# Two rounds of expert layers: indirect transfers of the first experts without a bound on their indices

**Trace summary.** One profiled execution on the slowest core, in us unless ns is written; L12 is line 12 of the kernel. 1 busy time (PEld: TensorE's weight loads), 2 busy tenths in 40 slices (PEclk: granted clock), 3 DMA queues, 4 the chain that ended last, 5 costly groups with the idle time before them and its releaser, 6 DMA issues. The chain is left out here.

```text
span 1975.1 us, 29720 instructions
## 1 busy us (share of the span) xinstructions
PE 1752.3 (89%) x10292; PEld 1052.6 (53%) x10299; DVE 1008.6 (51%) x2638; ACT 889.1 (45%) x1684; POOL 787.5 (40%) x772
## 2 busy tenths in 40 slices
PE   5799999999837989468999999999955999999997
PEld 3456655665526877333344444443332666766675
DVE  4566666677455444218777777777520122122211
ACT  4476666665602222144777777766731111111110
POOL 3221567766615787522123124211123234333323
PEclk8899999999958999879999999999977999999999
DMA  6554565533307888544332433231132133333314
GB/s 153 164 179 128 164 168 154 171 108 111 116 32 188 175 170 170 88 124 146 98 118 85 127 118 102 89 114 61 51 98 92 25 84 87 81 81 86 71 31 132
DMA packets 210324, 223.98 MB, mean 113 GB/s; under 512 B 40048, under 2 KB 200818, under 8 KB 209511
## 3 DMA queue, kind: packets, MB, share of 16 engines
q1 hardware_dynamic: 176490, 177.54, 30.2%
q0 software_dynamic: 33408, 44.69, 11.9%
q10 hardware_dynamic: 288, 0.00, 0.0%
HBM read 156.14 MB, written 87.06 MB: 123 GB/s over the span
## 5 line engine op out<-in xcount | busy, mean ns | idle before, releaser
L991 DVE TENSOR_REDUCE nmx<-mxb 128x1 f32<-128x512 f32 (+2 forms) x866 | 502.4, 609 | 251.4 <-PE mxb L733 129.5
L828 ACT ACTIVATE pt<-stb 128x512 f32<-128x512 f32 x832 | 474.2, 600 | 248.8 <-PE stb L752 123.3
L730 PE MATMUL mxb<-kst,qst 96*128 96x512 bf16 (+2 forms) x986 | 317.2, 343 | 19.5 <-DVE nmx L991 15.8
L749 PE MATMUL stb<-qst,kst 99*128 99x512 bf16 (+4 forms) x1024 | 327.7, 343 | 7.3 <-DMA qst<-m3T 4.5
L765 PE MATMUL ob<-pt,va 128*32 128x512 f32 (+3 forms) x2048 | 218.7, 522 | 2.5 <-ACT pt L828 1.7
L749 PEld LDWEIGHTS stb<-qst,kst 102*128 102x128 bf16 (+1 forms) x1024 | 99.6, 99 | 214.8 <-ACT pt L828 131.6
L1348 POOL DMA_INDIRECT slots<-number,place x192 | 189.1, 985 | 58.6 <-issue 58.5
L1318 POOL TENSOR_TENSOR qk<-qk,parts 128x512 f32<-128x512 f32 x60 | 68.4, 1162 | 323.1 <-ACT qk L867 208.4
L1883 POOL DMA_INDIRECT x_after_l<-e_y,e_token x56 | 87.2, 1557 | 243.0 <-DVE e_y L1848 229.6
L730 PEld LDWEIGHTS mxb<-kst,qst 99*128 99x128 bf16 (+1 forms) x986 | 96.6, 98 | 119.8 <-DVE nmx L991 60.0
L1638 POOL DMA_INDIRECT x_after_l<-e_y,token x64 | 103.9, 1624 | 47.6 <-DMA x_after_l<-e_y,token 20.0
(11 more groups left out here) (274 smaller groups left out, 2938.7 us busy)
## 6 DMA issues: line engine op xcount, KB each, us to landing
kst<-qk_parts SPq DMA_DIRECT2D x384, 64.0 KB, 2.3
qst<-qk_parts SPq DMA_DIRECT2D x384, 64.0 KB, 2.3
qk_parts<-parts SPq DMA_DIRECT2D x14, 1536.0 KB, 6.5
rows<-rows SPq DMA_DIRECT2D x15, 1060.0 KB
crow<-in_ctx SPq DMA_DIRECT2D x16, 512.0 KB, 3.9
x_after_l<-xres SPq DMA_DIRECT2D x16, 512.0 KB, 3.3
e_gu_nat<-in_L_ffn_gate_up_proj SPq DMA_DIRECT2D x64, 128.0 KB
qst<-in_L_ffn_w SPq DMA_DIRECT2D x8, 1024.0 KB, 7.1
```

What stands on the lines that cost most here:

```text
L730: last = pe.matmul(out, qst[par][0:rows_used, h, qt * P:(qt + 1) * P], kst[par][0:rows_used, h, 0:nk], start=True, stop=not causal)
L749: last = pe.matmul(bank[:, to:to + S - q_from(kt)], kst[par][0:ROWS, h, kt * P:(kt + 1) * P], qst[par][0:ROWS, h, q_from(kt):S], start=Tru ...
L828: act.activation(pt[:, slot(b, u), q0:S], stb[no % N_ST][:, q0:S], ACT.Exp, scale=SCALE).then_inc(s["st_free"], 1)
L991: last = dve.tensor_reduce(nmx[:, qt, h:h + 1], got[:, at:at + k_to(qt)], AX.X, ALU.max, negate=True)
```

**Timings so far.**

- median of 3 runs: 1976.51 us (1975.58 to 1977.41)
- profiled execution: 1977.09 us, span of its records 1975.1 us
- mean granted TensorE clock: 0.952 of full speed
- TensorE matmul busy: 1752.3 us (89%)
- VectorE busy: 1008.6 us (51%)
- ScalarE busy: 889.1 us (45%)
- GpSimd busy: 787.5 us (40%)

**Task.**

```python
x = x + jnp.tanh(g_xattn[0]) * _L0_xattn_ref(_layernorm(x), ctx_1024, ...)
x = x + jnp.tanh(g_ffn[0]) * _L0_ffn_ref(_layernorm(x), ...)     # the change acts here
x = x + jnp.tanh(g_xattn[1]) * _L1_xattn_ref(_layernorm(x), ctx_1024, ...)
x = x + jnp.tanh(g_ffn[1]) * _L1_ffn_ref(_layernorm(x), ...)

# _L0_ffn_ref: blocks of B, S = 2, 256 tokens of the 4096, E = 32, F = 192, CAPACITY = 256, TOP_K = 8
topw, topi = jax.lax.top_k(softmax(x @ gate_weight.T), TOP_K)
topw = topw / topw.sum(-1, keepdims=True)
oh = jax.nn.one_hot(flat_e, E)
pos = (jnp.cumsum(oh, axis=0) * oh).sum(-1) - 1
buf = jnp.zeros((E, CAPACITY, H)).at[flat_e, pos].set(flat_x, mode='drop')
gate, up = jnp.split(jnp.einsum('ech,efh->ecf', buf, gate_up_proj), 2, axis=-1)
eo = jnp.einsum('ecf,ehf->ech', silu(gate) * up, down_proj)
out = (eo.at[flat_e, pos].get(mode='fill', fill_value=0) * flat_w[:, None]).reshape(N, TOP_K, H).sum(1)
```

**Change tried.** The gathers and the accumulating additions of the first experts no longer give a bound (`bounds_check`) for their indices, nor say that an index above it is an error. Every other indirect transfer of the kernel keeps its bound.

```diff
             def gather(e):
                 ...
                 for i in range(TILES):
                     pool.indirect_dma_start(row[e % N_ROW][:, i, :], None, table,
-                                            bass.IndirectOffsetOnAxis(token[:, TILES * e + i:TILES * e + i + 1], 0),
-                                            bounds_check=T + CAP0 - 1, oob_is_err=True).then_inc(rows_in[e % N_ROW], 16)
+                                            bass.IndirectOffsetOnAxis(token[:, TILES * e + i:TILES * e + i + 1], 0)).then_inc(rows_in[e % N_ROW], 16)
 
             def add(e):
                 ...
                 for i in range(TILES):
                     pool.indirect_dma_start(x, bass.IndirectOffsetOnAxis(token[:, TILES * e + i:TILES * e + i + 1], 0), y[e % 3][:, i, :], None,
-                                            bounds_check=T + SPARE - 1, oob_is_err=True, compute_op=ALU.add).then_inc(added[e % 2], 16)
+                                            compute_op=ALU.add).then_inc(added[e % 2], 16)
```

**After the run.** The kernel needs nearly the same time, 0.41% less.

The kernel takes 1967.52 us (median of 7 runs, 1963.59 to 1970.89) where the kernel before, timed beside it, takes 1975.55 us (median of 7). The ratio is 0.9959, with a 95% interval of 0.9948 to 0.9970: about 8.0 us off, 5.9 to 10.3 by the interval. The change is faster by more than its scatter.

What follows compares the result with a forecast made beforehand. GpSimd's operations were taken to pace the first experts until 803 us, then additions waiting for landings. Savings of 5.4 us and 0.4 us in the tail, cut to 4.5 us for losses, gave 1976.5 - 4.5 = 1972 us, range 1963 to 1978.

Steps and rivals of the forecast that it cites:

- GpSimd's own operations set the pace: First experts, about 620 to 803 us: two gathers, two additions and four gaps, 6.54 us an expert, pace the stage.
- 50 ns on each operation: Saving estimated for move and check together in each gather and addition: 5.4 us over 27 experts, 0.4 us in the tail.
- If the moves vanish each shortens a gap: If only the 29 ns register moves vanish: 0.12 us an expert, 3.2 us over 27 experts, 0.2 us in the tail.
- the prediction's other case: Check runs beside other work and the move is hidden in the 0.30 us gap: nothing changes; same time given 0.44.
- Some is lost where an addition waits for a landing: Part of the saving vanishes where TensorE leads or additions await landings, 20.0 us in all; 4.5 us kept.
- The later stages shift as they are: Stages after the first experts were to move in time unchanged.
- TensorE as the next limit, after some 14 us: TensorE waited 25.2 us for gathered rows, 11.4 at the start; at most some 14 us winnable before it limits.

**Why the prediction was right on the time and wrong on several of its steps.**

**The main cause.** The whole change took 8.0 us off. The additions of an expert may start only when those of the expert before have landed. With a bound stated as a constant the queue of GpSimd first waits, then loads the bound into a register, and only then starts the addition. That puts 0.80 us between landing and start in the middle of the stage and 0.75 us at its end, instead of 0.27. This half microsecond lies on the chain that paced the stage. With the bounds of the additions alone taken away the kernel took 0.9957 of its time before (0.9943 to 0.9972), with those of the gathers alone 0.9999 (0.9988 to 1.0011). With all bounds kept and their registers loaded once the kernel took 0.9969 (0.9958 to 0.9979), and the first additions of the last four experts stood some 5.95 us apart, as with the whole change, instead of 6.4. Traced once each, the two kernels that keep the gathers' bound but start their additions in time have a stage that is 4.0 and 4.6 us shorter; in the four traces of kernels whose gathers have no bound and whose additions start in time, it is 6.7 to 9.5 us shorter. So by the traces the late start gives roughly half of it by itself, and the shorter gathers, which gave nothing by themselves, add the rest once it is gone.

**"GpSimd's own operations set the pace": half of it.** The prediction added up the four operations of an expert and the gaps between them, 6.54 us, and put the middle of the stage down to that sum. The chain of additions was at least as long: 1.94 us from the first addition of an expert to the second, 3.8 us until that one lands where it lands quickly, 0.80 us until the next starts, 6.54 us. Every landing that took longer made the step longer, and in 21 of 27 steps the addition started at 0.80 us behind the landing; the measured mean step was 6.90 us. Two limits stood side by side, and shortening one gained nothing: with the gathers 0.07 us shorter and the additions as they were, the idle time before the additions took all of it back. After the change the chain is 1.93 + 3.8 + 0.27 = 6.0 us, and the operations, 6.43 us, are the longer unless a landing takes over 4.2 us. Only then can the shorter gathers count.

This could have been read in the trace of the kernel before. In 12 of the 27 steps the gap before an expert's first addition was 0.32 to 0.62 us with "issue" as the cause, while the gaps before the other three operations of a step were 0.30 or 0.31:

```profile
667.70 1.63 POOL L1638 DMA_INDIRECT x_after_l<-e_y,token  x1 [0.76 <-DMA x_after_l<-e_y,token]
669.63 1.58 POOL L1638 DMA_INDIRECT x_after_l<-e_y,token  x1 [0.30 <-issue]
...
674.31 1.63 POOL L1638 DMA_INDIRECT x_after_l<-e_y,token  x1 [0.35 <-issue]
```

The addition of 669.63 us landed at 673.51 us, and the next one started at 674.31 us, 0.80 us behind it, although the gap in front of it is only 0.35 us.

**"50 ns on each operation": mis-sized, and in the wrong place.** A gather got 0.07 us shorter, 4.4 us over 64 of them (67.8 to 63.4 us). An addition got no shorter, 1.63 and 1.58 us before, 1.63 and 1.59 after. Over all four operations of an expert that is 0.035 us each, and none of it could show until the late start was gone.

**"If the moves vanish each shortens a gap": wrong.** Between operations in close order the gap was 0.30 us with the move and without it. There the prediction's other case held, that the move is hidden in the gap. The move costs only behind a wait that is still open when the queue reaches it.

**"Some is lost where an addition waits for a landing": the wrong sign.** The prediction took the 20 us of those waits as a place where the gain would vanish. Much of the gain came from there: those waits fell from 20.0 to 14.4 us. For the end of the stage it had 0.4 us; the last four steps gave 25.71 - 23.83 = 1.9 us.

**The size.** 4.5 us were forecast and 8.0 measured (5.9 to 10.3). The time came out inside the range, but not by the mechanism that the sum was made of, so that was in good part luck. The trace puts 7.5 us into this stage, and three further executions, in which the gathers had no bound and no register was loaded behind a wait, gave 6.7, 9.3 and 9.5 us. The term that was missing from the sum is the half microsecond behind each open wait.

**"The later stages shift as they are": held.** From expert 31's additions to the end it was 1146.4 us before and 1146.5 us after, and 1144.1 to 1147.6 us in the traces of the other kernels.

**TensorE as the next limit, after some 14 us: not reached.** Its wait for gathered rows fell from 25.2 to 21.1 us, 10.8 of them at the start. It still waits.

The Trainium skill bears on the cause in two places. "Perfetto Trace Analysis", section Sequencer Loop, has engine instructions pushed into a queue where they wait for semaphores, while control instructions are executed by the sequencer itself. Read so, a register move that has to wait holds up the queue's front, and the addition behind it can't be prepared in the meantime. The traces agree: the move runs at 815.23 us, 0.02 us behind the landing, and the addition starts at 815.96; without the move the wait stands in the addition itself, which starts 0.26 to 0.27 us behind the landing. The same page of the Trainium skill, section DMA Instruction — SWDGE (GPSIMD), says that a record ends with the last descriptor written and not with the data moved. Here the addition of 811.39 us ends at 812.94 and lands at 815.2, and its 1.55 us were the same while the chain around it changed by 0.5 us.

**What stays open.** How the gain divides when only the additions change: the timed runs say 8.5 us (5.5 to 11.3), as much as the whole change, the one trace of its stage 4.0 us; with all bounds kept and loaded once they say 6.1 us (4.2 to 8.3) and 4.6 us. How much the gathers add on top is therefore known only roughly: the traces say 2.1 to 5.5 us, and the timed runs don't separate it from nothing. Whether a move that no transfer reads would delay an addition as well isn't shown. What within a gather takes the 0.07 us is open.

**What to carry to other kernels.**

Behind a wait that ends a chain, count what the queue must still do before the operation starts, and not the operation alone: here a constant that was loaded into a register for each transfer cost 0.5 us behind every open wait and nothing elsewhere. A bound can stay if its register is loaded once ahead of the loop; that alone gave 0.3%. When two limits lie side by side, as 6.54 us of operations and a chain of 6.54 us or more here, taking from one shows nothing until the other is down too.

**What the runs showed of the hardware that was not expected.**

- A register move of 29 ns between a wait and the indirect transfer that reads it delayed that transfer by about 0.5 us (0.75 to 0.80 us from landing to start with it, 0.26 to 0.27 us without); in close order the gap was 0.30 us with it and without.
- A bound on 128 indices made a gather 0.07 us longer (1.10 and 1.03 to 1.02 and 0.97 us), and an accumulating addition not at all.
- In one and the same program, TensorE was granted 0.69 of full speed (between its two levels, 1.2 and 2.4 GHz) or 1.00 (2.4 GHz) from 545 to 556 us, and the following stage began at 594.78 or 590.32 us.
